# A cross-attention front end reordered: first projection ahead of the queries, low-rank products among the tiles, their stores on ScalarE's queue

### Which function is being tuned?

```python
x = x + xattn(layernorm(x), ctx, ctx, mask, Wq, bq, Wk, bk, Wv, bv, Wo, bo)   # cross-attention
x = x + attn(layernorm(x), Wq, Wk, Wv, Wo, gamma, beta)                      # causal self-attention
x = x + ffn(layernorm(x), qweights, scales, biases, lora_a, lora_b, ...)     # 3 blocks, 6 linears
# one linear of the ffn
w    = (q / 7.5 - 1.0) * repeat(scale, 16)
base = einsum('btd,od->bto', x, w) + bias
y    = base + einsum('btr,or->bto', einsum('btd,rd->btr', x, la), lb)        # rank 32
```

### Which lines change?

Four things. The key weights and the first context chunk are loaded first, their low parts are made by GpSimd and VectorE, and step -35 follows directly; the token statistics, the transposes and the four query products are placed at steps -27 to -13 (`QSTEP = -20`), in buffers of their own, and the query stacks and the first key stacks follow them. The 24 low-rank products run at steps -17 to -2, 1.5 a step. Their copies to `x_sb` are stored by a DMA that ScalarE issues itself, where SyncE had issued it. The third chunk's first tile is a key tile, where it was a value tile. Weight chunks are handled every 6.5 steps from step 8, where it was every 7 from step 4, and the second half's key weights are cast two tiles earlier than its value weights.

```diff
 TILES = (("k", 0, 0), ("v", 0, 0), ("v", 1, 0), ("k", 0, 1), ("v", 0, 1), ("k", 1, 0), ("v", 1, 1), ("k", 1, 1),
-         ("v", 0, 2), ("v", 1, 2), ("k", 0, 2), ("k", 1, 2), ("k", 0, 3), ("k", 1, 3), ("v", 0, 3), ("v", 1, 3))
+         ("k", 0, 2), ("v", 0, 2), ("v", 1, 2), ("k", 1, 2), ("k", 0, 3), ("k", 1, 3), ("v", 0, 3), ("v", 1, 3))
 NTILE = len(TILES)
...
-WSTEP = [4 + 7 * j if j < NW // 2 else 107 + 7 * (j - NW // 2) for j in range(NW)]
-LSTEP = [j - 28 for j in range(NW)]
+WSTEP = [8 + 13 * j // 2 if j < NW // 2 else 107 + 7 * (j - NW // 2) for j in range(NW)]
+LSTEP = [2 * j // 3 - 17 for j in range(NW)]
+QSTEP = -20
...
+            sp.dma_start(wraw[:, 0], wview(wkT)[:, :, 0:256]).then_inc(s_w[0], 16)
             for k in range(KD):
                 ctx_load(0, k)
-            load_kv_weights(0, wraw)
-            sp.dma_start(b_k[:, :, 0:2], bk.rearrange("p (a m) -> p a m", a=2)).then_inc(s_cst, 16)
+            sp.dma_start(b_k[:, :, 0:2], bk.rearrange("p (a m) -> p a m", a=2)).then_inc(s_bk, 16)
+            sp.dma_start(wraw[:, 1], wview(wvT)[:, :, 0:256]).then_inc(s_w[1], 16)
+            for k in range(KD):
+                ctx_load(1, k)
...
+            sp.dma_start(x_sb[:], x.rearrange("(b p) d -> p b d", p=P)).then_inc(s_x, 16)
+            sp.dma_start(wq_raw[:], wview(wqT)).then_inc(s_wq, 16)
+            sp.dma_start(b_q[:], bq).then_inc(s_cst, 16)
...
+            def load_lora():
+                for t, src in enumerate((f_la, f_lbT)):
+                    for quad in range(4):
+                        sp.dma_start(lora_raw[32 * quad:32 * quad + 32, t], src.rearrange("f r d -> r f d")).then_inc(w_lora, 16)
+
+            def store_queries():
+                q_store = q_dram.rearrange("s (m p) t -> p s m t", p=P)
+                sp.wait_ge(s_qh, KD)
+                sp.wait_ge(s_ql, KD)
+                for part in range(2):
+                    sp.dma_start(q_store[:, part], qparts[:, part].bitcast(F32)).then_inc(q_out, 16)
...
-            def lora_store(j):
-                sp.wait_ge(l_ev, j + 1)
-                sp.dma_start(l_dram[j], x_sb[:, j % 4]).then_inc(l_out[j % 4], 16)
-
...
+                if n == -NG + 3:
+                    load_lora()
+                if n == QSTEP + 9:
+                    store_queries()
+                if n == QSTEP + 13:
+                    sp.wait_ge(q_out, 32)
+                    stack_queries(0)
...
+                            if i == 0:
+                                made = max(made, QSTEP + 9 + 2 * h + half)
...
-                    if n == max(-NG, 16 * (q - 1) - 7):
+                    if n == max(QSTEP + 14, 16 * (q - 1) - 7):
                         stack_queries(q)
                 for j in range(NW):
-                    if n == LSTEP[j] + 2:
...
+            pool.wait_ge(s_w_hi, 1)
+            nc.gpsimd.tensor_tensor(wlo[:, 0], wraw[:, 0], whi[:, 0].bitcast(F32), ALU.subtract).then_inc(s_w_lo, 1)
...
+                if n == QSTEP - 6:
+                    pool.wait_ge(s_wq_hi, 1)
+                    nc.gpsimd.tensor_tensor(wq_lo[:], wq_raw[:], wq_hi[:].bitcast(F32), ALU.subtract).then_inc(s_wq_lo, 1)
...
+            def ctx_ready(g, k):
+                if g == 0:
+                    pe.wait_ge(s_c_lo0, k + 1)
+                else:
+                    pe.wait_ge(s_c_lo, KD * (g - 1) + k + 1)
+
+            def tokens_transposed():
+                pe.wait_ge(s_id, 5)
+                pe.wait_ge(s_xn, 1)
+                for k in range(KD):
+                    for b in range(B):
+                        mm = nc.tensor.transpose(ps[:, 4 + k, ksl(b)], xn0[:, b, ksl(k)], ident[:])
+                    mm.then_inc(s_t0, 1)
+
+            def queries(m):
+                if m == 0:
+                    pe.wait_ge(s_wq_lo, 1)
+                    pe.wait_ge(s_t0l, KD)
+                wait(pe, s_ql, m - 1)
+                split_product(ps[:, m % 2], [(wq_hi[:, k, ksl(m)], wq_lo[:, k, ksl(m)], xnT_hi[:, k], xnT_lo[:, k])
+                                                 for k in range(KD)], s_q)
...
+                if p == 0:
+                    pe.wait_ge(s_ql, KD)
...
-                if n in LSTEP:
-                    lora_product(LSTEP.index(n))
+                if n == QSTEP - 2:
+                    tokens_transposed()
+                for m in range(KD):
+                    if n == QSTEP + 2 * m:
+                        queries(m)
                 for piece in range(pieces_by(n - 1), pieces_by(n)):
                     kv_part(piece // KD, piece % KD)
+                for j in range(NW):
+                    if n == LSTEP[j]:
+                        lora_product(j)
...
+                act.wait_ge(l_ev, j + 1)
+                act.dma_start(l_dram[j], x_sb[:, j % 4]).then_inc(l_out[j % 4], 16)
+
+            def query_weights_high():
+                act.wait_ge(s_wq, 16)
+                nc.scalar.copy(wq_hi[:], wq_raw[:]).then_inc(s_wq_hi, 1)
+
...
+                if n == QSTEP - 7:
+                    query_weights_high()
+                if n == QSTEP - 2:
+                    tokens_high()
+                for m in range(KD):
+                    if n == QSTEP + 2 * m + 1:
+                        queries_high(m)
+                if 0 <= n - (LSTEP[0] - 2) < 2 * NF:
+                    lora_high(n - (LSTEP[0] - 2))
+                for j in range(NW):
+                    if n - 1 == LSTEP[j]:
+                        lora_copy(j)
 
...
             kv_weights_hi(0, 0, wraw)
             for k in range(KD):
                 ctx_hi(0, k)
+                dve.wait_ge(s_c_hv, k + 1)
+                nc.vector.tensor_tensor(clo[:, 0, k], craw[:, 0, k], chi[:, 0, k].bitcast(F32), ALU.subtract).then_inc(s_c_lo0, 1)
             kv_weights_hi(0, 1, wraw)
-            for k in range(KD):
-                dve.wait_ge(s_t0h, k + 1)
-                nc.vector.tensor_tensor(xnT_lo[:, k], ps[:, k], xnT_hi[:, k].bitcast(F32), ALU.subtract).then_inc(s_t0l, 1)
-
-
-            dve.wait_ge(s_m, 16)
-            link(nc.vector.tensor_scalar(mbias[:], mraw, 0.0, NEG, ALU.is_equal, ALU.mult))
-            link(nc.vector.tensor_reduce(nanfix[:, 0:1], mbias[:], AX.X, ALU.max))
-            link(nc.vector.tensor_scalar(nanfix[:, 1:2], nanfix[:, 0:1], 0.1 * NEG, None, ALU.is_gt))
-            link(nc.vector.reciprocal(nanfix[:, 2:3], nanfix[:, 1:2]))
-            link(nc.vector.tensor_tensor(nanfix[:, 3:4], nanfix[:, 1:2], nanfix[:, 2:3], ALU.mult))
-            for m in range(KD):
+            dve.wait_ge(s_w_hi, 2)
+            nc.vector.tensor_tensor(wlo[:, 1], wraw[:, 1], whi[:, 1].bitcast(F32), ALU.subtract).then_inc(s_w_lo1, 1)
...
-            dve.wait_ge(s_tab, 7)
             for n in range(-NG - AHEAD, NT + LAG + 1):
                 if (n + LEAD) % 2 == 0 and 0 <= n + LEAD < 2 * NPAIR:
                     mask_half((n + LEAD) // 2)
+                if n == tile_step(4 * NTILE - 3) + 1:
+                    kv_weights_hi(1, 0, wraw1)
                 if n == tile_step(4 * NTILE - 1) + 1:
-                    kv_weights_hi(1, 0, wraw1)
                     kv_weights_hi(1, 1, wraw1)
+                if n == QSTEP - 7:
+                    token_statistics()
+                if n == QSTEP - 6:
+                    rstd(mark, lambda value: dve.wait_ge(s_vec, value), range(B))
+                    tokens_normed()
+                if n == QSTEP - 1:
+                    tokens_low()
+                if n == QSTEP:
+                    mask_bias()
+                for m in range(KD):
+                    if n == QSTEP + 2 * m + 1:
+                        queries_low(m)
```

More of the change, by code:

```diff
@@ L174, in build @@
         vh[0] = sb("vh_even", [P, S2 // P, HI, VW], BF16, st1)
+        kparts = sb("kparts", [P, 2, 2, S2], F32R, st1)
         st0 = ExitStack()
+        wq_raw = sb("wq_raw", [P, KD, D], F32, st0)
+        wq_hi = sb("wq_hi", [P, KD, D], F32R, st0)
         xnT_hi = sb("xnT_hi", [P, KD, D], F32R, st0)
@@ L178, in build @@
         st0.close()
-        kparts = sb("kparts", [P, 2, 2, S2], F32R, st1)
+        st0 = ExitStack()
+        wq_lo = sb("wq_lo", [P, KD, D], F32R, st0)
+        st0.close()
         kst = sb("kst", [P, KSLOTS, S2], F32R, st1)
@@ L192, in build @@
         sm = sb("sm", [P, 2, S2], F32, st1)
+        st0 = ExitStack()
+        mraw = sb("mraw", [P, S2], I32, st0)
+        st0.close()
         pthi = sb("pthi", [P, PTR, 4, P], F16, st1)
@@ L204, in build @@
         xn0 = sm[:, 0, :].rearrange("p (b d) -> p b d", b=B)
-        mraw = sm[:, 1, :].bitcast(I32)
         wraw1 = x_sb[:].rearrange("p b d -> p (b d)").rearrange("p (a k o) -> p a k o", a=2, k=KD)
@@ L254, in build @@
         s_w_hi, s_w_lo = sem("kv_weights_hi"), sem("kv_weights_lo")
+        s_w_lo1, s_c_lo0, s_bk = sem("first_v_weights_lo"), sem("first_ctx_lo"), sem("k_bias_loaded")
         s_c = [[sem("ctx_loaded%d_%d" % (n, k)) for k in range(KD)] for n in range(2)]
@@ L316, in _ @@
         def _(sp):
[L317 to L323, removed]
```

(88 more changed lines are left out.)

5 lines of the change are left out of this document (removed).

### What did one profiled run look like?

How to read it: one execution, slowest core, us unless ns; L and a number is a source line. 1 busy time by engine, 2 the same in 40 slices (tenths; PEclk the granted TensorE clock), 3 DMA queues, 4 the chain that set the end, 5 groups by cost and what they waited for, 6 DMA issues and landing times.

```text
span 967.5 us, 18130 instructions
## 1 busy us (share of the span) xinstructions
PE 857.7 (89%) x6736; PEld 731.9 (76%) x6736; DVE 669.2 (69%) x1419; ACT 529.2 (55%) x889; POOL 429.6 (44%) x397
## 2 busy tenths in 40 slices
PE   1999889999999979999999999999987598668997
PEld 1788778887888868788789878888766487547775
DVE  7553656777775757677677677667896538878676
ACT  2464656666665556566566656656774247622222
POOL 5545555758555544576666574333233122400020
PEclk9999999999998999999999999999999799889999
DMA  9778765976877566478868729652832052013201
GB/s 275 211 239 251 217 203 173 259 216 183 222 205 205 147 166 156 141 201 232 234 204 232 213 92 251 176 145 64 212 95 89 1 174 88 1 40 136 87 1 44
DMA packets 81995, 156.70 MB, mean 162 GB/s; under 512 B 13042, under 2 KB 21234, under 8 KB 81778
## 3 DMA queue, kind: packets, MB, share of 16 engines
q1 hardware_dynamic: 81908, 155.55, 56.3%
HBM read 83.15 MB, written 22.02 MB: 109 GB/s over the span
## 4 chain that ended last, share of the span: by engine, by line
PE 59%; DVE 20%; DMA 7%; POOL 6%; issue 4%; SPq 3%; ACT 3%; DVEq 0%; ACTq 0%; POOLq 0%
PE ps L718 9%; PE ps L689 5%; PE ps L706 5%; PE ps L690 5%; PE ps L691 5%; DMA craw<-in_ctxT 4%; PE ps L681 4%; PE ps L679 4%; PE ps L680 4%; PE ps L736 3%; POOL clo L510 3%; DVE ptlo L1170 3%; DVE sm L1159 3%; PE ps L737 2%; PE ps L776 2%
## 5 line engine op out<-in xcount | busy, mean ns | idle before, releaser
L941 ACT CAST pthi<-ps 128x512 f16<-128x512 f32 x256 | 149.6, 585 | 200.7 <-PE ps L718 199.6
L510 POOL TENSOR_TENSOR clo<-craw,chi 128x512 fp32r<-128x512 f32 x128 | 164.4, 1308 | 139.9 <-DVE chi L1068 133.0
L1170 DVE TENSOR_TENSOR ptlo<-ps,pthi 128x512 f16<-128x512 f32 x256 | 173.5, 682 | 4.9 <-ACT pthi L941 4.2
L718 PE MATMUL ps<-ident,sm 128*128 128x128 f32 x1024 | 162.5, 282 | 16.0 <-DVE ptlo L1170 15.4
L689 PE MATMUL ps<-whi,chi 128*128 128x256 f32 x512 | 159.5, 311 | 18.4 <-POOL clo L510 15.2
L718 PEld LDWEIGHTS ps<-ident,sm 128*128 128x128 f32 x1024 | 119.9, 144 | 38.5 <-DVE ptlo L1170 10.5
L935 ACT ACTIVATE sm<-sm,nb 128x1024 f32<-128x1024 f32 x128 | 147.7, 1154 | 0.2
L690 PE MATMUL ps<-whi,clo 128*128 128x256 f32 x512 | 147.0, 287 | 0.0
L691 PE MATMUL ps<-wlo,chi 128*128 128x256 f32 x512 | 146.8, 287 | 0.0
L689 PEld LDWEIGHTS ps<-whi,chi 128*128 128x128 f32 x512 | 100.4, 196 | 24.6 <-POOL clo L510 19.9
L679 PE MATMUL ps<-chi,whi 128*128 128x512 f32 x256 | 110.3, 431 | 5.2 <-issue 3.6
(11 more groups left out here) (168 smaller groups left out, 1839.3 us busy)
## 6 DMA issues: line engine op xcount, KB each, us to landing
kst<-kparts SPq DMA_DIRECT2D x384, 128.0 KB, 3.4
craw<-in_ctxT SPq DMA_DIRECT2D x128, 256.0 KB, 4.6
lora_scratch<-x_sb SPq DMA_DIRECT2D x24, 256.0 KB, 3.7
x_sb<-in_fqT SPq DMA_DIRECT2D x24, 256.0 KB, 2.9
x_sb<-in_fsT SPq DMA_DIRECT2D x24, 256.0 KB, 3.5
x_sb<-lora_scratch SPq DMA_DIRECT2D x24, 256.0 KB, 4.9
w_scratch<-f_hi SPq DMA_DIRECT2D x24, 256.0 KB, 2.3
w_scratch<-x_sb SPq DMA_DIRECT2D x24, 256.0 KB, 2.8
```

Source lines behind the costliest of these rows:

```text
L510: nc.gpsimd.tensor_tensor(clo[:, g % 2, k], craw[:, g % 2, k], chi[:, g % 2, k].bitcast(F32), ALU.subtract).then_inc(s_c_lo, 1)
L718: mm = nc.tensor.transpose(ps[:, 4 + n % TB, ksl(y)], sm[:, h % 2, ksl(4 * t + y)], ident[:])
L941: nc.scalar.copy(pthi[:, n % PTR], ps[:, 4 + n % TB].rearrange("p (y q) -> p y q", y=4)).then_inc(pt_hi, 1)
L1170: nc.vector.tensor_tensor(ptlo[:, n % PTR], ps[:, 4 + n % TB].rearrange("p (y q) -> p y q", y=4), pthi[:, n % PTR], ALU.subtract).then_inc ...
```

### What were the times without the change?

| | |
|---|---|
| time, median of 2 runs | 973.22 us (969.57 to 976.88) |
| profiled execution | 969.27 us, span 967.5 us |
| PE busy | 857.7 us, 89% |
| DVE busy | 669.2 us, 69% |
| ACT busy | 529.2 us, 55% |
| POOL busy | 429.6 us, 44% |
| DMA | 156.70 MB, mean 162 GB/s |
| mean granted TensorE clock | 0.968 of full speed |

### What was expected?

The prediction took TensorE to set the time once the first projection tiles run, after a front waiting for the context. From 973 us it took 12 at the front and 9 at the third chunk: 952 us, range 940 to 965.

### Did it help?

The edit saved 2.6% of the run time.

The changed kernel takes 949.16 us (median of 11 runs, 944.28 to 956.68) against 974.63 us for the kernel before in its 10 runs; the ratio is 0.974, 95% interval 0.970 to 0.978. It is faster by some 25 us.

A forecast was written before the change was run, and what follows sets the result against it.

The forecast's parts named there:

- Step one: At the front, early key tiles bring the first attention step to 10 + 62 + 13 + some 7 = 92 us: 12 us gained.
- strongest way to the other side: Front: landing stores stop ScalarE, tile evictions wait, queries stack late; 8 us lost there, 2 saved behind, 979 us.
- The bound from the bytes: Before the first attention step, about 25 MB must pass the DMA engines: 104 us at 240 GB/s, 72 to 97 at full share.
- Step two: Third chunk opened by a key tile: 9 us of TensorE's 15.2 us low-part waits come back, the rest reappears as VectorE waits.
- Step three: ScalarE pays for each of 24 store issues, 0.59 us if they cost what SyncE's do, and waits for their landing.

### Why was the prediction right on the time and wrong in its steps?

The forecast was 952 us, from 973 us less 12 us at the front and less 9 us at the third chunk, in a range of 940 to 965. Measured were 949.2 us against 974.6. The sum held by luck: the front gave nothing, and the third chunk gave about three times its term.

The main cause of the outcome is the third chunk's first tile, a key tile where it was a value tile. With that one tile moved and nothing else the kernel took 948.1 us against 976.7, ratio 0.9726 (0.9657 to 0.9795). With everything else changed and that tile left as it was it took 971.2 us against the same 976.7, ratio 0.9956 (0.9915 to 0.9996).

Step one, that the front brings the first attention step from 104 to about 92 us, failed: the first attention weights left at 111.1 us in the profiled execution, 6.8 us later than before. The forecast was 10 us to the first tile, 62 from there to the first attention weights as before, 13 of query work and 7 of new waits. Before, the first tile began at 36.2 us, with the first context chunk, where 62 us to the attention mean 42; TensorE's windows from the first tile to the first attention weights, before and after, give the rest:

```profile
36.17 0.47 PE L679 MATMUL ps<-chi,whi 128*128 128x512 f32 x1 [1.61 <-ACT qparts L889]
36.17:104.30 68.13, 62.67 (x358) 0.95 0.79 252
8.50:111.10 102.60, 79.08 (x414) 0.89 0.79 234
```

The first tile came at 8.5 us, 1.5 better than forecast. The stretch behind it was 68.1 us before, not 62. The busy time in it rose by 16.4 us, not 13, and the idle time by 18.1 us, not 7 (5.5 before, 23.5 after): 8.5 + 68.1 + 16.4 + 18.1 = 111.1. So the waits were the term most too small. 12.5 us of them are one wait of the first scores for the first query stack. SyncE issues that stack behind twelve key stack transfers, whose issues took 1.35 us each in the median where later ones took 0.59. With the stack issued two steps earlier the first eviction came at 108.0; the stack then had to wait for the queries to land in DRAM, 11.3 us after their issue. With an eighth of the bytes of the low-rank stores it came at 105.2, with both at 99.5. The last wait ahead of the first attention weights, 3.3 us for ScalarE's copy of a low-rank product, goes back to a context quarter that landed at 108.7 us, whose cast stands before the copy in ScalarE's stream. The half-speed clock adds little: the mean granted clock until the first eviction was 0.97 before and 0.90 after, but most of the low stretch fell on idle time, and it cost an estimated 5 us of busy time against 3. The forecast had named late query stacks and a ScalarE that is held, with 8 us lost in the front, as its strongest way to the other side, but gave this too little weight in the sum.

The bound from the bytes (about 25 MB, so 72 to 97 us were the DMA engines full) was right in its size, 26 MB at 234 GB/s until 111 us, but was not the limit as put: from 36 to 60 us after the change the engines were used at a share of 0.32 (104 GB/s), since the transfers of queries and key stacks wait for work that had been moved behind, and then stood at 0.85. Without 5.5 MB of stores the kernel gained 5.9 us at the first eviction, not the 23 us that 5.5 MB take at 240 GB/s.

Step two, 9 us from the third chunk with the rest of the waits coming back elsewhere, had the right mechanism and was mis-sized: by the ratio it measured some 27 us. The idle part was right. Against 13.0 us of waits for low parts that went (110 to 690 us), TensorE's idle time in the attention fell by 9.6 us, and its waits for the low parts of the attention weights rose from 8.2 to 12.7. What was missing is busy time, 8.3 us for the same number of matmuls in the profiled pair, and most of that is the clock. The three waits of 0.23, 1.01 and 0.61 us at each opening of the third chunk were followed in five cases of seven by a fall of the granted clock from 1.00 to 0.50 for some 3.4 us, once for nearly 7, in which TensorE had work. With the tile moved, these waits and the falls beside them were gone, and four falls were left at other places, of seven before; an estimated 5 to 6 of the 8.3 us go with the clock and some 2 with matmuls that were longer right behind a wait.

The profiled pair thus explains 17.9 us. The median difference is larger; the profiled execution of before was one of its quickest, and over all runs the mean granted clock rose from 0.963 to 0.975, which on some 860 us of TensorE busy time is an estimated 10 us beside the 9.6 of idle time. The remaining 7 or so are not told apart by a trace. The clock isn't all of it: four executions of before at a mean clock of 0.968 to 0.970 took 967.0 to 971.6 us, and one with the tile moved at 0.971 took 950.2. In the whole change the mean clock of an execution is 0.964 in the median, hardly above before: what the attention won the front and the tail gave back.

The Trainium skill, in "TensorE: Matmul & The Clock Gate", section "Part 1: The HAM clock gate (the "warmup" mystery)", says that a hardware monitor passes half or all of the clock pulses by how busy the array has been. The trace agrees on the two levels, 0.50 and 1.00, and on falls that come at waits; it also shows that the same waits don't always bring one.

Step three, 0.59 us for each store issue on ScalarE, was too dear: the issues took 0.33 us in the median, with single ones of 1.09 and 1.53. With the stores given back to SyncE the kernel took 953.1 us against the 949.2, within the uncertainty. The Trainium skill, in "DMA: Bandwidth & Descriptors", section "Issuing engines are not separate DMA queues", says that starting transfers from several engines saves only the issuing time. No trace here shows a faster landing from ScalarE's queue: the stores landed after 5.1 us in the median there, and after 3.3 us with the stores alone given back to SyncE.

Partly open is why the attention takes 606.2 us in the whole change and 612.7 with the tile alone. Of the 6.5 us, 4.0 are idle time, and 3.6 of these are one gap. In the kernel before, and with the tile alone, TensorE stands idle for 3.6 us at the first key tile of the second half of the heads, until GpSimd has made the low part of its key weights. In the kernel before, the first of GpSimd's two pieces ends at 352.3 us and the tile starts at 352.4:

```profile
349.58 5.05 POOL L503 TENSOR_TENSOR wlo<-x_sb,whi 128x1024 fp32r<-128x1024 f32 x2 [0.63 <-DVE whi L1064]
352.41 0.73 PE L679 MATMUL ps<-chi,whi 128*128 128x512 f32 x1 [3.61 <-issue]
```

The whole change casts these key weights two tiles earlier, and there the gap is gone, and with it the fall of the clock that followed it (nearly 7 us long with the tile alone). No run changed this by itself, nor the later start of the weight chunks (step 8 instead of 4).

### What carries over to other kernels?

A short wait in a stream that is busy all the time can be worth more than its length, if the clock falls behind it: price it by idle time and by the granted clock of the windows that follow, and look for an order of tiles that needs the late operand last. An early start of the busiest engine gives nothing if the first work that needs everything (here the first scores and transposes) still ends at the same transfer; follow the chain to that point before counting the gain. And in an in-order stream of DMA issues, place the transfer that is needed first ahead of those that are needed later, and count the time of the issues themselves and the landing of what it reads: twelve issues took 19.5 us here, and the queries took 11.3 us to land in DRAM.

### What did the runs show of the hardware that was not expected?

The same three waits of 1.85 us in all, within 3.5 us, were followed by half the granted clock in five of seven places of one execution and by none in two. A single wait of 3.6 us (at 352 us before, 339 us with the tile moved) was followed by a fall both times, and so were single ones of 2.1 and 2.2 us (397 and 539 us with the tile moved), but one of 2.4 us (at 343 us before) was not.

SyncE's issues of the same 128 KB key stack transfer took 1.35 us in the median from 68 to 88 us and 0.59 from 90 to 105. In the first stretch 2 MB of queries were on their way to DRAM, the second of them for 11.7 us; what makes an issue long wasn't tried alone.

One execution of the changed kernel with the old tile order took 1376.85 us at a mean granted clock of 0.558, while its nine others lay between 964.59 and 975.28 us. Its windows after the front show TensorE busy without a break, so in this stretch it alone sets the time:

```profile
136.00:836.00 700.00, 700.00 (x3900) 547.78 (x3899) 321.14 (x566) 290.79 (x446) 281.89 (x251) 0.56 0.47 130
```
